# Second feed-forward product of six super tiles computed as seven block products instead of eight

### Which function is being tuned?

```python
# x: (8, 4096, 1024) f32, one batch entry per core
xn = _layernorm(x, axis=-1)
s = _L0_attn_ref(xn, w_qkv, w_out, b_out)      # windows of 4 tokens, stride 2, 8 heads
# feed-forward part:
h = jnp.square(jax.nn.relu(jnp.einsum('bsd,fd->bsf', xn, W_fc)))   # first product, 1024 -> 4096
y = jnp.einsum('bsf,df->bsd', h, W_proj)                           # second product, 4096 -> 1024
def step(mem, _):
    reset = spike_fn(mem - 1.0)
    mem_new = 0.9 * mem + y - reset * 1.0
    return (mem_new, spike_fn(mem_new - 1.0))
_, spks = jax.lax.scan(step, zeros_like(y), None, length=5)
g = silu(sum(spks) / 5)
out = x + s * g
```

### Which lines change?

For super tiles 1 to 6 the second product is split in two by two blocks: two halves of the 4096 contraction rows, two sets of 256 tokens (tiles 0 and 2, tiles 1 and 3 of the super tile), two halves of the output columns. The four output blocks are made from seven block products of 32 matmuls each (four contraction quarters, four chunks each, two token tiles), where the plain way takes eight. Five of the seven take a sum or difference of two parts of `hsb`, which DVE makes in bf16 (20 instructions of 1024 columns per super tile, four slots of `hsum`). Five take a sum or difference of two weight blocks. These are the same for all super tiles: DVE makes them once, in 20 instructions of 2048 columns during super tiles 0 and 1, SP stores them in HBM (10 MB), and POOL's queue loads them again for each of the six super tiles in pieces of 1 MB into four slots, which lie where two of the four weight blocks were. The products are combined in PSUM by further accumulation, by one copy of ACT and by adds of DVE through `tz`. `xnc` now holds one super tile, `xi` two tiles, `acc` four, and silu is applied in place. Super tiles 0 and 7 are computed as before; the two overwritten weight blocks are loaded again ahead of super tile 7.

```diff
+CHUNKS = [fc for k in range(16) for fc in (k, 16 + k)]
...
+BLOCKED = range(1, 7)
+BLOCKS = (2, 5, 4, 3, 1, 7, 6)
+SUMMED = (2, 5, 1, 7, 6)
+STREAMED = (4, 3, 1, 7, 6)
+RING_SLOTS = 4
...
+def threshold_order():
+    tiles, halves = [], []
+    for s in range(NS):
+        if s in BLOCKED:
+            tiles += [4 * s, 4 * s + 2, 4 * s + 1, 4 * s + 3]
+            halves += [(4 * s + t, nh) for t, nh in ((1, 0), (3, 0), (0, 1), (2, 1), (0, 0), (2, 0), (1, 1), (3, 1))]
+        else:
+            tiles += [4 * s + tt for tt in range(4)]
+            halves += [(4 * s + tt, nh) for tt in range(4) for nh in range(2)]
+    return tiles, halves
...
-    sb("xnc", [128, 2 * 4096], BF16, 99328)
+    sb("xnc", [128, 4096], BF16, 99328)
+    sb("hsum", [128, 4 * 1024], BF16, 107520)
+    sb("stage1", [128, 2048], BF16, 107520)
     sb("prA", [128, 16 * C], BF16, 115712)
     sb("prB", [128, 16 * C], BF16, 148480)
     sb("hrl", [128, 2 * 512], F32, 181248)
-    sb("xi", [128, 3 * C], F32, 185344)
-    sb("sti", [128, 2 * C], BF16, 197632)
-    sb("acc", [128, 2 * C], BF16, 201728)
-    sb("gsb", [128, 2 * C], BF16, 205824)
+    sb("xi", [128, 2 * C], F32, 185344)
+    sb("acc", [128, 4 * C], BF16, 193536)
+    sb("sti", [128, 2 * C], BF16, 201728)
+    sb("tz", [128, 2 * 512], F32, 205824)
+    sb("stage0", [128, 2048], BF16, 205824)
...
+    CHAIN = {2: 0, 4: 0, 7: 0, 5: 1, 3: 1, 6: 1, 1: 2}
+    chains = ((pY[0], pY[1], pT[:].bitcast(F32)), (pY[2], pY[3], pD[2][:]))
...
+    def half_quarter(i, j, q):
+        return hs5[:, 16 * i + 4 * q: 16 * i + 4 * q + 4, :, j, :]
+    def sum_slot(n):
+        return A["hsum"][:, 1024 * (n % 4): 1024 * (n % 4) + 1024].rearrange("p (k g c) -> p k g c", k=4, g=2)
+    def ring_slot(n):
+        r = n % RING_SLOTS
+        return w1[:, 8 * r: 8 * r + 8, 512:1024] if r < 2 else w2[:, 8 * r - 16: 8 * r - 8, 0:512]
...
+        def block(s, m):
+            if m == 2:
+                E.wait_ge(v_ac, 8 * s)
+            elif m == 4:
+                E.wait_ge(a_m, 2 * s)
+            elif m == 3:
+                E.wait_ge(v_t, 4 * s - 2)
+            elif m == 7:
+                E.wait_ge(v_ac, counted(4 * s + 3, 0))
+            elif m == 6:
+                E.wait_ge(v_ac, counted(4 * s + 2, 1))
+                E.wait_ge(v_t, 4 * s)
+            for q in range(4):
+                if m in SUMMED:
+                    n = token_half_sum(s, m, q)
+                    E.wait_ge(v_a, n + 1)
+                elif m == 4 and q == 0:
+                    E.wait_ge(a_h, 32 * s + 32)
+                if m in STREAMED and q % 2 == 0:
+                    piece = ring_piece(s, m, q // 2)
+                    E.wait_ge(d_r[piece % RING_SLOTS], 16 * (piece // RING_SLOTS + 1))
+                for k in range(4):
+                    kc = 4 * q + k
+                    for g in range(2):
+                        if m in SUMMED:
+                            held = sum_slot(n)[:, k, g, :]
+                        else:
+                            held = hs5[:, kc, g, 0, :] if m == 3 else hs5[:, 16 + kc, g, 1, :]
+                        if m in STREAMED:
+                            moving = ring_slot(piece)[:, 4 * (q % 2) + k, :]
+                        else:
+                            moving = w1[:, kc, 0:512] if m == 2 else w2[:, kc, 512:1024]
+                        mm = E.matmul(chains[g][CHAIN[m]], held, moving, start=(kc == 0 and m in (2, 5, 1)),
+                                      stop=(kc == 15), skip_group_check=True)
+                mm.then_inc(p_f, 1)
...
+            if s in BLOCKED:
+                for m in BLOCKS:
+                    block(s, m)
+                continue
...
+        def take_m2(s, g):
+            E.wait_ge(p_f, made(s, 2, 3))
+            E.activation(A["tz"][:, 512 * g: 512 * g + 512], chains[g][0], AF.Copy).then_inc(a_m, 1)
         for s in range(NS):
-            for g in REST:
-                if g[1] != s:
-                    continue
+            left = TILES[4 * s - 4: 4 * s] if s - 1 in BLOCKED else [4 * s - 1] if s > 0 else []
+            for n, g in enumerate(g for g in REST if g[1] == s):
                 evacuate(g)
-                if g[2] == 3 and s > 0:
-                    gate(4 * s - 1)
-            for tt in range(3):
-                gate(4 * s + tt)
+                if n % 3 == 2 and left:
+                    gate(left.pop(0))
+            if s in BLOCKED:
+                take_m2(s, 0)
+                take_m2(s, 1)
+            else:
+                for tt in range(3):
...
+        def weight_sum(n):
+            q = slice(4 * (n % 4), 4 * (n % 4) + 4)
+            b11, b12, b21, b22 = w1[:, q, 0:512], w1[:, q, 512:1024], w2[:, q, 0:512], w2[:, q, 512:1024]
+            left, right, how = {4: (b21, b11, ALU.subtract), 3: (b12, b22, ALU.subtract), 1: (b11, b22, ALU.add),
+                                7: (b21, b22, ALU.add), 6: (b11, b12, ALU.add)}[STREAMED[n // 4]]
+            if n >= 2:
+                E.wait_ge(d_ws[n % 2], 16 * (n // 2))
+            E.tensor_tensor(A["stage%d" % (n % 2)][:].rearrange("p (k c) -> p k c", k=4), left, right,
+                            how).then_inc(v_ws, 1)
+        def token_half_sums(s, m, quarters=range(4)):
+            for q in quarters:
+                n = token_half_sum(s, m, q)
+                if n >= 4:
+                    old = n - 4
+                    E.wait_ge(p_f, made(old // 20 + 1, SUMMED[old % 20 // 4], q))
+                if m == 2:
+                    E.wait_ge(a_h, squared(s, 16 + 4 * q + 3))
+                (i0, j0), (i1, j1), how = {2: ((0, 1), (1, 1), ALU.add), 5: ((0, 0), (1, 0), ALU.add),
+                                           1: ((0, 0), (1, 1), ALU.add), 7: ((1, 0), (1, 1), ALU.subtract),
+                                           6: ((0, 1), (0, 0), ALU.subtract)}[m]
+                E.tensor_tensor(sum_slot(n), half_quarter(i0, j0, q), half_quarter(i1, j1, q), how).then_inc(v_a, 1)
+        def fold_m5(s, g):
+            tz = A["tz"][:, 512 * g: 512 * g + 512]
+            E.wait_ge(p_f, made(s, 5, 3))
+            E.wait_ge(a_m, 2 * s - 1 + g)
+            E.tensor_tensor(tz, chains[g][1], tz, ALU.add).then_inc(v_t, 1)
+        def fold_m1(s, g):
+            tz = A["tz"][:, 512 * g: 512 * g + 512]
+            E.wait_ge(p_f, made(s, 1, 3))
+            E.wait_ge(v_t, 4 * s - 3 + g)
+            E.tensor_tensor(tz, chains[g][2], tz, ALU.subtract).then_inc(v_t, 1)
+        def last_sum(s, m, g):
+            tz, y = A["tz"][:, 512 * g: 512 * g + 512], chains[g][CHAIN[m]]
+            E.wait_ge(p_f, made(s, m, 3))
+            E.wait_ge(v_t, 4 * s - 1 + g)
+            own(E.tensor_tensor(y, y, tz, ALU.add))
+            E.wait_ge(v_me, me[0])
...
+            if s == 1:
+                for n in range(8, 20):
+                    weight_sum(n)
+                E.wait_ge(d_ws[1], 16 * 10)
+            if s in BLOCKED:
+                token_half_sums(s, 2)
+                token_half_sums(s, 5)
+                if s == 1:
+                    E.wait_ge(d_ws[0], 16 * 10)
+                fold_m5(s, 0)
+                fold_m5(s, 1)
+                token_half_sums(s, 1)
+                for g in range(2):
+                    E.wait_ge(p_f, made(s, 4, 3))
+                    spikes(4 * s + 2 * g + 1, 0, chains[g][0])
+                for g in range(2):
+                    E.wait_ge(p_f, made(s, 3, 3))
+                    spikes(4 * s + 2 * g, 1, chains[g][1])
+                    token_half_sums(s, 7, (2 * g, 2 * g + 1))
+                fold_m1(s, 0)
+                fold_m1(s, 1)
+                token_half_sums(s, 6)
+                for g in range(2):
+                    last_sum(s, 7, g)
+                    spikes(4 * s + 2 * g, 0, chains[g][0])
+                for g in range(2):
+                    last_sum(s, 6, g)
+                    spikes(4 * s + 2 * g + 1, 1, chains[g][1])
+                continue
...
+        def store_weight_sum(n):
+            E.wait_ge(v_ws, n + 1)
+            E.dma_start(ws_sc[n // 2, :, 2048 * (n % 2): 2048 * (n % 2) + 2048], A["stage%d" % (n % 2)][:]).then_inc(d_ws[n % 2], 16)
...
+        for n in range(2):
+            E.wait_ge(d_ws[n], 16 * 10)
+        for n in range(10 * len(BLOCKED)):
+            if n >= RING_SLOTS:
+                old = n - RING_SLOTS
+                E.wait_ge(p_f, made(old // 10 + 1, STREAMED[old % 10 // 2], 2 * (old % 2) + 1))
+            E.dma_start(ring_slot(n), ws_sc[n % 10, :, :].rearrange("p (k c) -> p k c", k=8)).then_inc(
+                d_r[n % RING_SLOTS], 16)
+        E.wait_ge(p_f, made(6, 6, 3))
+        E.dma_start(w1[:, :, 512:1024], pr_sc[:, 0:16, 512:1024]).then_inc(d_pb, 16)
+        E.dma_start(w2[:, :, 0:512], pr_sc[:, 16:32, 0:512]).then_inc(d_pb, 16)
...
```

(184 more changed lines are left out.)

### Where does the old version spend its time?

How to read it: one execution, slowest core, us unless ns; L and a number is a source line. 1 busy time by engine, 2 the same in 40 slices (tenths; PEclk the granted TensorE clock), 3 DMA queues, 4 the chain that set the end, 5 groups by cost and what they waited for, 6 DMA issues and landing times.

```text
span 1419.4 us, 19565 instructions; the slowest of 8 cores (1402.7 to 1419.4 us)
## 1 busy us (share of the span) xinstructions
PE 1388.6 (98%) x6920; PEld 652.8 (46%) x6920; DVE 567.2 (40%) x926; ACT 532.3 (38%) x896; POOL 45.7 (3%) x60
## 2 busy tenths in 40 slices
PE   7898999989999999999999999999999999999998
PEld 4454444444444454444444444444444444444444
DVE  3455665555553452161162053063054045045035
ACT  4442332333333264306406505504603713712721
POOL 0000100000010010000000000000000000000002
PEclk9999999999999999999999999999999999999999
DMA  9898689998978367032032032023023013003103
GB/s 251 265 182 164 132 152 164 137 141 126 166 115 159 77 208 237 1 104 75 1 104 75 1 102 77 1 80 99 0 68 112 0 45 113 22 18 94 38 1 104
DMA packets 100798, 142.28 MB, mean 100 GB/s; under 512 B 58208, under 2 KB 59616, under 8 KB 99680
## 3 DMA queue, kind: packets, MB, share of 16 engines
q1 hardware_dynamic: 84544, 100.14, 26.7%
q0 software_dynamic: 16160, 40.90, 16.7%
HBM read 113.89 MB, written 46.14 MB: 113 GB/s over the span
## 4 chain that ended last, share of the span: by engine, by line
PE 92%; DMA 4%; DVE 2%; issue 1%; ACT 0%; SPq 0%; DVEq 0%; ACTq 0%
PE pD L336 31%; PE pS L462 16%; PE pO L462 15%; PE pD L316 14%; PE pD L327 7%; PE pD L345 7%; DMA pwT<-pw 3%; PE pO L402 1%; PE pS L377 1%; DMA stA<-w_qkv 1%; DMA xs<-x 0%; DVE acc L753 0%; DVE cc L636 0%; DVE pS L634 0%; PE pT L388 0%
## 5 line engine op out<-in xcount | busy, mean ns | idle before, releaser
L316 PE MATMUL pD<-xnT,wq 128*128 128x512 bf16 x1024 | 237.2, 387 | 5.0 <-DVE wq L699 3.7
L336 PE MATMUL pD<-xnc,fcA 128*128 128x512 bf16 x1024 | 223.8, 379 | 0.0
L336 PE MATMUL pD<-xnc,fcB 128*128 128x512 bf16 x1024 | 222.3, 379 | 0.0
L483 ACT ACTIVATE hrl<-pD 128x512 f32<-128x512 f32 x256 | 152.9, 597 | 178.4 <-PE pD L336 178.2
L750 DVE TENSOR_SCALAR acc<-pS 128x512 bf16<-128x512 f32 (+1 forms) x33 | 22.6, 684 | 446.6 <-PE pS L462 445.9
L486 ACT ACTIVATE hsb<-hrl 128x512 bf16<-128x512 f32 x256 | 161.0, 629 | 23.5
L336 PEld LDWEIGHTS pD<-xnc,fcB 128*128 128x128 bf16 x1024 | 100.1, 98 | 120.9
L336 PEld LDWEIGHTS pD<-xnc,fcA 128*128 128x128 bf16 x1024 | 100.1, 98 | 119.5
L316 PEld LDWEIGHTS pD<-xnT,wq 128*128 128x128 bf16 x1024 | 99.2, 99 | 117.5 <-issue 14.1
L573 ACT ACTIVATE gsb<-acc 128x1024 bf16<-128x1024 bf16 x31 | 32.6, 1053 | 319.2 <-DVE acc L753 319.2
L345 PE MATMUL pD<-wo,oT 128*128 128x512 bf16 x512 | 117.4, 383 | 2.0 <-ACT oT L522 2.0
(11 more groups left out here) (81 smaller groups left out, 858.6 us busy)
## 6 DMA issues: line engine op xcount, KB each, us to landing
xi<-x SPq DMA_DIRECT2D x32, 512.0 KB, 6.1
out<-xi SPq DMA_DIRECT2D x31, 512.0 KB, 3.9
xt<-x SPq DMA_DIRECT2D x24, 512.0 KB, 7.4
xn_sc<-xnT POOLq DMA_DIRECT2D x8, 1024.0 KB, 7.5
st_sc<-stt SPq DMA_DIRECT2D x32, 256.0 KB, 2.4
wpr_sc<-w_projT POOLq DMA_DIRECT2D x16, 512.0 KB, 10.2
xnc<-xn_sc SPq DMA_DIRECT2D x8, 1024.0 KB, 9.5
sti<-st_sc SPq DMA_DIRECT2D x32, 256.0 KB, 6.4
```

Source lines behind the costliest of these rows:

```text
L316: mm = E.matmul(bank[:], A["wq"][:, base: base + 128], xnT[:, kc, c0: c0 + 512], start=(kc == 0), stop=(kc == 7))
L336: mm = E.matmul(bank[:], A["fcA" if part < 16 else "fcB"][:, w0: w0 + 128], A["xnc"][:, x0: x0 + 512], start=(kc == 0), stop=(kc == 7))
L483: E.activation(dst, pD[n % 3][:], AF.Relu if kind == "fc" else AF.Copy).then_inc(a_d, 1)
```

### How fast was the old version?

| quantity | value |
|---|---|
| median of 3 runs (lowest to highest) | 1415.27 us (1414.6 to 1417.92) |
| the profiled execution: its time / span of its slowest core | 1420.9 us / 1419.4 us |
| spans of the eight cores | 1402.7 to 1419.4 us |
| granted PE clock of the slowest core, mean | 0.992 of full |
| PE matmul busy | 1388.6 us, 98% of the span |
| DVE busy / ACT busy | 567.2 us, 40% / 532.3 us, 38% |
| chain that ended last: share of PE / of DMA | 92% / 4% |
| bytes moved by DMA, mean rate | 142.28 MB, 100 GB/s |

### What did the forecast say?

The prediction took PE to bound the kernel where the change acts. 41.4 us saved, less 4 for DVE and 6 for the ring, gave about 31 us less: 1384 us, range 1372 to 1411.

### Faster or slower?

Change in run time: -2.8%.

The changed kernel took 1377.28 us (median of four runs) against 1416.41 us for the kernel before in the same comparison; the ratio is 0.9721 with a 95% interval of 0.9702 to 0.974. That is 39 us less, faster by 2.8%. Ratios leave out runs in which the clock of one die was disturbed (the changed kernel has one, at 1431 us); medians of few runs can still contain them.

A forecast was written before the change was run, and what follows sets the result against it.

The forecast's parts named there:

- Eight block products to seven: Second product, super tiles 1 to 6: 224 matmuls in place of 256, 6.9 us less each, 41.4 us in all.
- The third of the four token sums: DVE, sixth block: sums stand behind four threshold half tiles, the third about 0.6 us late; DVE costs about 4 us.
- Other sums, the copies and the weight sums: Work beside PE: all other sums in time; 20 weight sums, about 1.4 us each, fit beside PE.
- The ring: Weight pieces on POOL's queue: about 4.4 us per MB, leaving about 1 us of waiting per super tile, 6 in all.
- The worse rate: Ring at the 4 MB weight load's 5.4 us per MB: six pieces would end about 6 us late.
- The rival: Ring pieces in 1 KB rows, 7.5 us each in turn: some 19 us waiting per super tile, about 1490 us; slower 0.08.
- The two terms that were too large: Costs set against the saving: about 4 us for DVE's late sums and 6 us for waiting on the ring.

### Why was the prediction right, and where a term missed?

The main cause of the 39 us is the number of matmuls. PE ran without a pause before (busy 801.00 of 801 us), so that each matmul left out is 0.216 us less, and 192 of them are 41.4 us. The stretch from the first to the last matmul that uses the second weight tile of the first product, which spans super tiles 0 to 7, fell from 801.0 to 761.1 us. With an eighth block product put back in each of the six super tiles and everything else left as changed, this stretch was 802.6 us, 1.6 us above the kernel before, and the whole kernel took 1.0013 times its time (interval 1.0002 to 1.0024). All the rest of the change together costs 1.6 us there.

By the Trainium skill, "TensorE: Matmul & The Clock Gate", section "Wait — 56ns, not 53.3ns?", back-to-back matmuls of 512 columns start 215.7 ns apart at the full clock. The traces agree: at a granted clock of 1.00 starts lie at 935.81, 936.02 and 936.24 us in the changed kernel, and 64 matmuls take 13.81 us in the kernel before.

The steps of the prediction, one by one:

- **Eight block products to seven save 41.4 us.** Right: the stretch fell by 39.8 us, and by 41.4 us (801.0 to 759.6 us) in a kernel in which DVE makes one late sum earlier (next point).
- **The third of the four token sums for the sixth block product is late, as DVE first works off thresholds: 0.6 us each time, 4 us in all.** The place and the cause were right, the size was not: the pause of PE was 0.28 us, 1.6 us in six super tiles. With this one sum made ahead of the fourth half tile of thresholds, the stretch fell by 1.6 us. The prediction took 3.9 us for a half tile of thresholds, which is its first start to its last end. Half tiles that follow one another start 3.78 us apart (927.03 less 923.25 in the changed kernel), because the next instruction starts before the last one ends in the records. Over four of them that is 0.5 us, enough for the error of 0.3 us. The prediction does not show how its 0.6 us was added up, so this reason for the error is argued and not shown.
- **Other sums, the copies and the weight sums are hidden behind PE.** Right: with the eighth product back, 1.6 us is all that is over, and the late sum accounts for 1.6 us.
- **The ring brings 1 MB in about 4.4 us and leaves 1 us of waiting in each super tile, 6 us in all.** This is the step that failed. The pieces cost PE nothing: with the four slots loaded once and never again, the stretch stayed at 761.2 us, and the pause of 0.28 us stayed too. The worse rate, 5.4 us per MB, came from a load of 4 MB in 21.4 us, ahead of the second product, which shared the DMA engines with loads of 1.25 and 0.5 MB. During the block products the ring had them almost to itself: 298 GB/s over 29 us, or 3.5 us per MB. That is the rate at which PE frees slots, so whether the DMA engines could do more stays open. The 1 us of waiting does not follow from the prediction's own figures either: six pieces at 4.4 us take 26.4 us, and it allowed 27 us for them.
- **The rival: pieces come 7.5 us one after the other, and the kernel takes 1490 us.** It took the time to landing for the time between landings. The pieces did land 7.9 us after their issue, but two or three were under way together, and one came each 3.45 us. What counts is whether some 0.5 us to the issue and the landing fit into the time from a slot's release to its next use: 10.35 us with four slots, 6.9 us with three. With three slots and nothing else changed, the kernel took 1390.7 us, and PE waited up to 2.5 us for a piece. The doubt about the ring was well placed, then, but the fourth slot had paid for it.

The two terms that were too large make 2.4 us and 6 us, 8.4 us in all. The forecast of 1384 us was 6.7 us above the measured 1377.3 us; the rest is within the spread of the medians (that of the kernel before was 1415.3 us when the forecast was made and 1416.4 us beside the changed kernel).

### What carries over to other kernels?

Where PE runs without a gap, fewer matmuls are worth their spacing in full, and the question is only whether what replaces them stays off PE's path. Lay DVE's in-order list against the blocks with start-to-start times, and put what PE waits for ahead of what can be done later. For a ring of slots make two comparisons. The time from a slot's release to the landing of its next piece has to fit into the use of (slots - 1) pieces, and the time in which PE uses up one piece has to cover the time in which the DMA engines can bring one. Here three slots failed the first comparison (7.7 us against 6.9 us), while with four slots the DMA engines kept up with a piece each 3.45 us.

### What did the runs show of the hardware?

- POOL's issue of a 1 MB load took 0.88 us (least and median of 60, most 0.91 us) although DVE was busy 26.0 of the 32 us from 916 to 948 us. The Trainium skill, "SBUF — State Buffer", section "SBUF: two separate sides", warns that a DVE instruction in a two-port mode locks out the descriptor writing of loads issued from POOL. DVE's bf16 sums ran beside these issues, and none was longer. By the Trainium skill, "VectorE: DVE Perf Modes", section "The perf-mode tier table (the rule you actually need)", `tensor_tensor` reaches no two-port mode and takes 1224 ns for 2048 bf16 columns; the weight sums of that size took 1.22 to 1.23 us here. What an instruction that locks would do to the ring was not tried.
- 56 MB of loads more or less beside the matmuls left their spacing as it was: from the first to the last matmul of the first product's second weight tile it is 761.1 us with them and 761.2 us without.
- The load of `xnc`, 1 MB, landed 9.5 us after its issue in the median before, with loads of `xi` and `sti` issued just ahead of it, and 4.8 us after, where it is issued at the start of the second product with no other load beside it. That the other loads make the difference is likely; no run changed this alone.
